# Rewriting the order of the steps of a two-stage graph network on every engine

## The chip, the cores and the metric

The kernel runs on one core of a Trainium2 chip. The metric is the time of one execution on the device in microseconds (us). The engines of the core are named as the profile names them: PE (TensorE, matmuls), DVE (VectorE), ACT (ScalarE), POOL (GpSimd) and SP (SyncE, whose queue issues most of the DMAs).

## What is computed

32 graphs of 256 nodes with 384 features pass through two parts, each with a residual and a layer norm.

```python
# part 1: two layers, then x = layernorm(x + h)
u = h @ h.T / sqrt(384); a = softmax(u)
delta = a * adj; attn = delta / (delta.sum(-1) + 1e-10)
ctx = (attn * upper) @ hl + diag(attn) * hs + (attn * lower) @ hr   # hl, hs, hr = h @ W.T + b
h = relu(normalised(ctx) * g + beta)
# part 2: 12 heads of 32, then x = layernorm(x + out)
scores = where(adj > 0, q @ k.T / sqrt(32) + beta * adj, -9e15)
out = softmax(scores) @ v
```

## The kernel before

A graph is called a batch, and its 256 nodes are two tiles of 128 partitions. The work on one batch is cut into named steps of four stages. Stage A is layer 1 (`turn_x`, `a_scores`, `a_mask`, `a_proj`, `a_turn`, `a_mix`, `h_norm`, `h_apply`), stage B is layer 2 and the first norm (`turn_h`, `b_...`), stage C is the attention (`turn_y`, `q`, `k`, `v`, `scores`, `weights`, `attend`), stage D is the residual and the last norm (`c_sum` to `c_store`). The stages of four successive batches are interleaved: iteration t of the loop does stage A of batch t, B of t-1, C of t-2 and D of t-3. A step's suffix is its part: `a_proj.0` to `.5` are six projections (left, self and right weights for two tiles), `scores.0` to `.11` are the twelve heads in the order of `HEADS`.

The order of the steps is written out by hand for each engine in the table `ORDER` (lines 46 to 77). "-1" behind a step says that it belongs to the batch of one iteration earlier. Each engine runs its list from left to right, iteration after iteration, and a step waits on semaphores for what it needs. So an engine that waits holds up all that stands behind in its list.

The steps that the change moves most, with their lines:

- Every matmul of PE goes through the helper of line 383; the three kinds of transposes have lines of their own (x L390, h L400, y L411). The transposes of x, h and y share one PSUM bank, `bank_t`: `turn_y.1` waits until `turn_y.0` was read by ACT (high part, L584) and DVE (low part, L755). Projections, q, k and v share the two banks `bank_w`; q.2 waits for DVE's part of q.0 (L863), and so on alternately.
- `a_scores` and `b_scores` fill `bank_u` (L383); DVE reduces it (L764), ACT takes the exponential (L596), DVE masks it with `adj_in` (L774).
- The attention of one head: PE `scores.k` into one of two banks `bank_s`; DVE masks and takes the minimum (L883); ACT takes the exponential (L682); ACT and DVE in the step `weights.k` write the high and the low half in fp16 into `halves[:, k % 2]` (L690, L888); SP transposes this by DMA into `pT[:, k % 2]` (L355); PE `attend.k` multiplies by v into `bank_o`; DVE normalises every two heads (L898, L899).
- SP's `q_stack.r` and `k_stack.r` (L313) copy a quarter of the heads' q and k, three DMAs each; `scores` needs them: heads of quarter 0 first, of quarter 1 from scores.3, of quarter 2 from scores.6, of quarter 3 from scores.9. `a_x`, `b_x`, `a_adj`, `b_adj`, `c_adj` load x and the adjacency into one buffer each.
- POOL does `q.0` (the mask's bias, L966 to L971), `q.2` (L976), `b_apply` (L984, L987), `c_sum` (L994, L998), `v` (L1005, L1007) and the triangular cuts of `a_turn` and `b_turn` (L955).

ACT's step `weights.k` waits for the transpose of two heads earlier, since it writes the half that the transpose reads:

```python
def weights(t, k):
    s = t - 2
    act.wait_ge(s_prob, NT * (NH * s + k + 1))
    wait(act, s_pt[k % 2], 16 * (NH // 2 * s + k // 2))
```

SP's issues it when DVE has written the low half:

```python
    sp.wait_ge(s_pt_lo, NH * s + k + 1)
    wait(sp, s_pv, NH * s + k - 1)
    sp.dma_start_transpose(pT[:, k % 2, :, :], halves[:, k % 2, :, :, :].rearrange("p i a s -> p (i a s)")
```

Of the kernel before, what the change touches and what calls it, by code (L numbers as in the profile page):

```python
# [44 lines left out]

ORDER = {
    "pe": """
        a_proj.2-1 scores.7-1 a_proj.3-1 attend.4-1 a_proj.4-1 a_proj.5-1 attend.5-1 scores.8-1 scores.9-1
        turn_y.0-1 turn_y.1-1 a_mix.0-1 turn_y.2-1 attend.6-1 scores.10-1 a_mix.1-1 attend.7-1 q.0 q.1
        scores.11-1 attend.8-1 q.2 k.0 attend.9-1 turn_h.0 k.1 k.2 turn_h.1 v.0 turn_h.2 v.1 attend.10-1  # L50
        turn_x.0 attend.11-1 b_scores.0 turn_x.1 scores.0 scores.1 b_proj.0 b_proj.1 turn_x.2 b_proj.2
        scores.2 b_proj.3 b_turn.0 b_proj.4 b_proj.5 scores.3 scores.4 a_scores.0 b_mix.0 attend.0 scores.5
        attend.1 b_mix.1 a_proj.0 a_proj.1 attend.2 a_turn.0 scores.6 attend.3""",
    "act": """
        a_proj.2-1 scores.7-1 weights.6-1 a_proj.3-1 b_norm2.0-1 a_proj.4-1 weights.7-1 b_out.0-1 a_proj.5-1
        turn_y.0-1 scores.8-1 turn_y.1-1 weights.8-1 scores.9-1 turn_y.2-1 weights.9-1 scores.10-1 q.0
        h_norm.0 q.1 weights.10-1 h_apply.0 q.2 scores.11-1 k.0 weights.11-1 turn_h.0 k.1 k.2 turn_h.1
        turn_h.2 v.0 turn_x.0 v.1 turn_x.1 scores.0 b_proj.0 weights.0 b_scores.0 b_proj.1 scores.1 weights.1
        turn_x.2 b_proj.2 b_proj.3 scores.2 weights.2 b_turn.0 c_norm.0 b_proj.4 b_proj.5 c_apply.0 c_store.0
        scores.3 weights.3 a_scores.0 scores.4 b_norm.0 weights.4 a_proj.0 b_apply.0 a_proj.1 scores.5  # L60
        weights.5 a_turn.0 scores.6""",
    "dve": """
        scores.7-1 b_resid.0-1 b_resid.1-1 b_norm2.0-1 weights.6-1 b_out.0-1 a_turn.0-1 weights.7-1 a_proj.4-1
        scores.8-1 a_proj.5-1 turn_y.0-1 attend.5-1 scores.9-1 turn_y.1-1 weights.8-1 a_mix.0-1 scores.10-1
        turn_y.2-1 weights.9-1 a_mix.1-1 h_norm.0 attend.7-1 q.0 h_apply.0 q.1 scores.11-1 weights.10-1 q.2
        k.0 weights.11-1 turn_h.0 k.1 attend.9-1 k.2 turn_h.1 turn_h.2 attend.11-1 turn_x.0 v.0 scores.0 v.1
        b_scores.0 turn_x.1 b_proj.0 weights.0 scores.1 b_proj.1 b_mask.0 scores.2 c_stat.1 weights.1 c_stat.0
        c_norm.0 turn_x.2 weights.2 b_turn.0 c_apply.0 scores.3 b_proj.4 b_proj.5 scores.4 a_scores.0
        weights.3 b_mix.0 a_mask.0 b_mix.1 b_norm.0 attend.1 b_apply.0 weights.4 scores.5 a_proj.0 a_proj.1
        attend.3 weights.5 scores.6""",  # L70
    "pool": """
        b_apply.0-1 a_turn.0-1 q.0 v.0 c_sum.0 v.1 b_turn.0 q.2""",
    "sp": """
        weights.6-1 a_x.0 weights.7-1 weights.8-1 c_adj.0 weights.9-1 weights.10-1 weights.11-1 q_stack.0
        k_stack.0 k_stack.3 b_adj.0 q_stack.1 q_stack.2 weights.0 k_stack.1 b_x.0 weights.1 a_adj.0 k_stack.2
        weights.2 weights.3 q_stack.3 weights.4 weights.5""",
}

SPLITS = {
# [14 lines left out]
def schedule(engine, t, batches):  # L94

    steps = []
    for word in ORDER[engine].split():
        step, _, late = word.partition("-")
        name, k = step.split(".")
        if name in STAGE_D:  # L100
            stage = 3
        elif name in STAGE_C:
            stage = 2
        else:
            stage = 0 if name.startswith("a_") or name == "turn_x" else 1
        at = t - int(late or 0)
        if 0 <= at - stage < batches:
            steps.append((name, int(k), at))
    return steps


def graph_attention_kernel(nc, x, adj, wl, ws, wr, bl, bs, br, ln_w, ln_b,
# [15 lines left out]
    with ExitStack() as ctx:  # L128
# [153 lines left out]
        def pipeline(eng, order, body):  # L282

            latest = max(int(word.partition("-")[2] or 0) for word in ORDER[order].split())
            anchors = SPLITS.get(order, "").split()
            for t in range(NB + 3 + latest):
                todo = []
                for name, k, at in schedule(order, t, NB):
                    if order == "pe" and (name, k, at) in (("b_proj", 0, 1), ("q", 0, 2)):
                        todo.append(("split", at, t))  # L290
                    if order == "pool" and (name, k, at) == ("q", 0, 2):
                        todo.append(("split", at, t))
                    todo.append((name, k, at))
                    if order == "dve" and (name, k, at) == ("turn_x", 2, 0):
                        todo.append(("constants", 0, t))
                    for piece, anchor in enumerate(anchors):
                        if anchor == f"{name}.{k}" and at == (0, 0, 1)[piece // BATCH]:
                            todo.append(("split", piece, t))
                body(t, todo)
# [5 lines left out]
        def _(sp):  # L305
# [65 lines left out]
            def body_and_weights(t, todo):  # L371
                run(steps, todo)
                for n in {0: (0, 1)}.get(t, ()):
                    load(n)

            pipeline(sp, "sp", body_and_weights)
            sp.wait_ge(s_out, 16 * NB)


        @block.tensor  # L380
        def _(pe):
# [164 lines left out]
            }  # L546
            pe.wait_ge(s_pool_c, 5)
            pipeline(pe, "pe", lambda t, todo: run(steps, todo))


        @block.scalar
        def _(act):
# [132 lines left out]
            def weights(t, k):  # L685
# [14 lines left out]
                "q": lambda t, k: qk(t, 0, k), "k": lambda t, k: qk(t, 1, k), "v": v, "scores": scores, "weights": weights,  # L700
            }
            pipeline(act, "act", lambda t, todo: run(steps, todo))


# [339 lines left out]
```

## Time and profile before

| what | value |
|---|---|
| median of 3 runs | 1868.86 us (1865.9 to 1870.3) |
| the profiled execution | 1870.3 us, span 1868.6 us |
| PE busy | 1733.6 us (93%) |
| DVE busy | 1555.1 us (83%) |
| ACT busy | 1267.5 us (68%) |
| POOL busy | 652.8 us (35%) |
| mean granted clock of TensorE | 0.975 |
| SP's queue (q1), share of the 16 DMA engines | 61.3% |

The span runs from the first to the last instruction and the execution's own time lies 1.7 us above it. Busy times are unions over the span; matmuls are pipelined, so a busy PE is not a PE at its peak. Between about 115 and 1755 us the iterations repeat, and the rows below come from one of them, shortly after 900 us.

### The profile page before, as it was taken

To read this page: it belongs to the slowest core of one execution; us is meant where nothing else is said; L and a number is where in the kernel's file an instruction comes from. 1 tells how busy PE (TensorE), PEld (TensorE's weight loads), DVE (VectorE), ACT (ScalarE), POOL (GpSimd) and SP (SyncE) were. 2 spreads that over 40 slices of the span, in tenths; PEclk is the share of its full clock that TensorE was granted. 3 is DMA by queue.
4 is the path that set the end of the run, shared out by engine and by line. 5 is a ranking of instruction groups with operands and counts; after the bars stand their busy time and mean duration, and the time that the engine had idled before them with its cause. 6 is when DMAs were issued, how large, how long until landed. Compare 5 with 4: busy or idle time off the path is not lost.

```text
span 1868.6 us, 39870 instructions
## 1 busy us (share of the span) xinstructions
PE 1733.6 (93%) x13120; PEld 1634.6 (87%) x13120; DVE 1555.1 (83%) x5383; ACT 1267.5 (68%) x3036; POOL 652.8 (35%) x777
## 2 busy tenths in 40 slices
PE   4899999999999999999999999999999999999963
PEld 4799989999999999998999999999999989999852
DVE  4578888988888988888898888899888889888864
ACT  3466767676776767676777677776767677776743
POOL 1223333344333334343234433333433333343431
PEclk9899999999999999999999999999999999999975
DMA  5047666666666666676667666666666666676655
GB/s 155 29 105 145 131 132 132 144 141 140 143 132 132 132 144 134 147 144 120 133 137 144 141 143 128 131 136 143 139 143 140 124 131 137 141 142 146 125 105 109
DMA packets 550036, 247.65 MB, mean 133 GB/s; under 512 B 423100, under 2 KB 549832, under 8 KB 549832
## 3 DMA queue, kind: packets, MB, share of 16 engines
q1 hardware_dynamic: 538928, 231.91, 61.3%
q10 hardware_dynamic: 10904, 13.20, 2.0%
q8 instruction: 106, 1.74, 0.4%
q14 instruction: 98, 0.80, 0.1%
HBM read 56.25 MB, written 12.58 MB: 37 GB/s over the span
## 4 chain that ended last, share of the span: by engine, by line
PE 62%; DVE 22%; ACT 8%; issue 3%; DMA 2%; POOL 1%; SPq 0%; ACTq 0%; DVEq 0%; POOLq 0%
PE bank_w L383 33%; PE bank_m L383 10%; PE bank_u L383 7%; PE bank_o L383 4%; DVE halves L888 4%; PE bank_s L383 4%; DVE bank_s L883 3%; ACT normed L631 2%; DVE stats_y L849 2%; DMA pT<-halves 2%; ACT bank_s L682 2%; DVE normed L846 2%; PE bank_t L400 2%; DVE hlrl L790 2%; ACT halves L690 2%
## 5 line engine op out<-in xcount | busy, mean ns | idle before, releaser
L682 ACT ACTIVATE bank_s<-bank_s,hmin 128x256 f32<-128x256 f32 x768 | 311.2, 445 | 127.3 <-DVE hmin L883 111.7
L883 DVE CUSTOM_DVE_ANT_0 bank_s<-bank_s,bias_adj 128x256 f32<-128x256 f32 x768 | 308.2, 446 | 40.9 <-PE bank_s L383 40.5
L888 DVE TENSOR_TENSOR halves<-bank_s,halves 128x512 f16<-128x512 f32 x384 | 262.5, 684 | 31.4 <-ACT halves L690 28.6
L690 ACT ACTIVATE halves<-bank_s 128x512 f16<-128x512 f32 x384 | 228.9, 596 | 10.8 <-DMA pT<-halves 6.3
L383 PE MATMUL bank_w<-w_graph0h,hT_ach 128*128 128x384 f32 x576 | 201.6, 350 | 10.5 <-DVE w_graph0l L743 5.8
L383 PE MATMUL bank_w<-w_graph1h,hT_bh 128*128 128x384 f32 x576 | 200.0, 347 | 0.0
L383 PE MATMUL bank_o<-v_parts,pT 128*128 128x99 bf16 (+1 forms) x3072 | 187.3, 205 | 13.2 <-DMA pT<-halves 10.0
L383 PE MATMUL bank_w<-w_graph0l,hT_ach 128*128 128x384 f32 x576 | 195.6, 340 | 0.0
L383 PE MATMUL bank_w<-w_graph0h,hT_acl 128*128 128x384 f32 x576 | 195.3, 339 | 0.0
L383 PE MATMUL bank_w<-w_graph1l,hT_bh 128*128 128x384 f32 x576 | 195.0, 339 | 0.0
L383 PE MATMUL bank_w<-w_graph1h,hT_bl 128*128 128x384 f32 x576 | 194.6, 338 | 0.0
L383 PEld LDWEIGHTS bank_o<-v_parts,pT 128*128 128x128 f16 x3072 | 140.3, 99 | 52.3 <-issue 31.7
L383 PE MATMUL bank_s<-k_st,q_st 96*128 96x256 f32 x768 | 160.7, 311 | 26.0 <-DVE halves L888 14.2
L966 POOL TENSOR_SCALAR v_rest<-adj_in 128x512 f32<-128x512 f32 x32 | 61.8, 1930 | 338.1 <-issue 284.9
L383 PE MATMUL bank_w<-hT_ach,w_qkvh 128*128 128x256 f32 x576 | 173.5, 301 | 1.2 <-DVE hT_acl L755 0.7
L955 POOL TENSOR_SCALAR_AFFINE_SELECT uph<-attTh 128x256 fp32r<-128x256 f32 x64 | 26.4, 413 | 392.8 <-DVE attTl L795 392.8
L383 PE MATMUL bank_w<-hT_acl,w_qkvh 128*128 128x256 f32 x576 | 162.2, 282 | 0.0
L383 PE MATMUL bank_w<-hT_ach,w_qkvl 128*128 128x256 f32 x576 | 162.1, 281 | 0.0
L984 POOL TENSOR_TENSOR normed<-normed,g_row 128x384 f32<-128x384 f32 x64 | 63.4, 1010 | 270.2 <-ACT normed L631 270.2
L383 PEld LDWEIGHTS bank_s<-k_st,q_st 96*128 96x128 f32 x768 | 116.8, 194 | 42.6 <-DVE halves L888 25.5
L611 ACT ACTIVATE hlrh<-bank_w 128x384 fp32r<-128x384 f32 x256 | 124.3, 486 | 43.5 <-PE bank_w L383 41.2
L790 DVE TENSOR_TENSOR hlrl<-bank_w,hlrh 128x384 fp32r<-128x384 f32 x256 | 137.5, 551 | 8.5 <-ACT hlrh L611 8.0
(177 smaller groups left out, 5328.5 us busy)
## 6 DMA issues: line engine op xcount, KB each, us to landing
x_in<-in_x SPq DMA_DIRECT2D x64, 384.0 KB, 3.7
adj_in<-in_adj SPq DMA_DIRECT2D x96, 256.0 KB, 3.6
q_st<-qk_hi SPq DMA_DIRECT2D x256, 96.0 KB, 2.3
k_st<-qk_hi SPq DMA_DIRECT2D x256, 96.0 KB, 2.2
q_st<-qk_lo SPq DMA_DIRECT2D x128, 96.0 KB, 2.2
k_st<-qk_lo SPq DMA_DIRECT2D x128, 96.0 KB, 2.2
out<-result ACTq DMA_DIRECT2D x32, 384.0 KB, 2.6
pT<-halves SPq DMA_TRANSPOSE x384, 3.2
```

Of the source, the lines that this page charges most:

```text
L383: return nc.tensor.matmul(dst, lhsT, rhs, start=start, stop=stop)
L400: last = nc.tensor.transpose(bank_t[:, i * P:(i + 1) * P], normed[:, i, k * P:(k + 1) * P], ident[:, :])
L611: nc.scalar.activation(hlr[0][:, i, m // 2, :], bank_w[i][:, 0:D], ACT.Copy).then_inc(s_proj_hi, 1)
L631: nc.scalar.activation(normed[:, i, :], mixed[:, i, :], ACT.Identity, bias=shift["b"][:, i:i + 1], scale=rstd["b"][:, i:i + 1]).then_inc(s ...
L682: nc.scalar.activation(bank[:, i * S:(i + 1) * S], bank[:, i * S:(i + 1) * S], ACT.Exp, bias=hmin[:, i, k:k + 1], scale=-1.0).then_inc(s_p ...
L690: nc.scalar.activation(halves[:, k % 2, :, 0, :], bank_s[k % 2][:, :].rearrange("p (i s) -> p i s", i=NT), ACT.Copy).then_inc(s_pt_hi, 1)
L790: ve.tensor_tensor(hlr[1][:, i, m // 2, :], bank_w[i][:, 0:D], hlr[0][:, i, m // 2, :], ALU.subtract).then_inc(s_proj_rd, 1)
L846: ve.scalar_tensor_tensor(normed[:, i, :], normed[:, i, :], 0.0, x_in[:, i, :], ALU.max, ALU.add).then_inc(s_resid, 1)
L883: ve.tensor_tensor_reduce(bank_s[k % 2][:, i * S:(i + 1) * S], bank_s[k % 2][:, i * S:(i + 1) * S], bias_adj[:, i, :], -SCALE, BIG, ALU.ad ...
L888: ve.tensor_tensor(halves[:, k % 2, :, 1, :], bank_s[k % 2][:, :].rearrange("p (i s) -> p i s", i=NT), halves[:, k % 2, :, 0, :], ALU.subtract
L966: gp.tensor_scalar(neg_adj[:, :, :], adj_in[:, :, :], 0.0, MASKED / SCALE, ALU.is_le, ALU.mult).then_inc(s_pool, 1)
L984: gp.tensor_tensor(normed[:, i, :], normed[:, i, :], g2_row[:, :], ALU.mult).then_inc(s_affine_mid, 1)
```

## The change

The table `ORDER` is rewritten for all five engines: the same steps, in another order. Most steps move by one or two places. Some that stood at the head of a list with "-1" now stand at its end without it. On SP, `k_stack.3` and `q_stack.3` move into the next iteration behind `weights.5`, and the stacks of quarters 1 and 2, the loads and the transposes of the first heads change places. On PE, `attend.5` and `scores.9` now stand between `turn_y.0` and `turn_y.1`. POOL does `c_sum` ahead of `v.0` and `b_turn` ahead of `v.1`. POOL's wait for the split weights of the third matrix is put at the head of iteration 2, where it stood directly ahead of `q.0` of batch 0.

```diff
--- before.py
+++ after.py
@@ -45,35 +45,35 @@
 
 ORDER = {
     "pe": """
-        a_proj.2-1 scores.7-1 a_proj.3-1 attend.4-1 a_proj.4-1 a_proj.5-1 attend.5-1 scores.8-1 scores.9-1
-        turn_y.0-1 turn_y.1-1 a_mix.0-1 turn_y.2-1 attend.6-1 scores.10-1 a_mix.1-1 attend.7-1 q.0 q.1
-        scores.11-1 attend.8-1 q.2 k.0 attend.9-1 turn_h.0 k.1 k.2 turn_h.1 v.0 turn_h.2 v.1 attend.10-1
-        turn_x.0 attend.11-1 b_scores.0 turn_x.1 scores.0 scores.1 b_proj.0 b_proj.1 turn_x.2 b_proj.2
-        scores.2 b_proj.3 b_turn.0 b_proj.4 b_proj.5 scores.3 scores.4 a_scores.0 b_mix.0 attend.0 scores.5
-        attend.1 b_mix.1 a_proj.0 a_proj.1 attend.2 a_turn.0 scores.6 attend.3""",
+        attend.4-1 a_proj.4-1 scores.8-1 a_proj.5-1 turn_y.0-1 attend.5-1 scores.9-1 turn_y.1-1 a_mix.0-1
+        attend.6-1 turn_y.2-1 attend.7-1 scores.10-1 a_mix.1-1 q.0 q.1 q.2 scores.11-1 k.0 attend.8-1
+        attend.9-1 turn_h.0 k.1 k.2 turn_h.1 v.0 turn_h.2 attend.10-1 v.1 turn_x.0 attend.11-1 b_scores.0
+        turn_x.1 scores.0 b_proj.0 scores.1 b_proj.1 b_proj.2 b_proj.3 b_turn.0 scores.2 turn_x.2 b_proj.4
+        scores.3 b_proj.5 a_scores.0 scores.4 b_mix.0 attend.0 scores.5 b_mix.1 attend.1 a_proj.0 a_proj.1
+        a_turn.0 attend.2 scores.6 attend.3 a_proj.2 scores.7 a_proj.3""",
     "act": """
-        a_proj.2-1 scores.7-1 weights.6-1 a_proj.3-1 b_norm2.0-1 a_proj.4-1 weights.7-1 b_out.0-1 a_proj.5-1
-        turn_y.0-1 scores.8-1 turn_y.1-1 weights.8-1 scores.9-1 turn_y.2-1 weights.9-1 scores.10-1 q.0
-        h_norm.0 q.1 weights.10-1 h_apply.0 q.2 scores.11-1 k.0 weights.11-1 turn_h.0 k.1 k.2 turn_h.1
-        turn_h.2 v.0 turn_x.0 v.1 turn_x.1 scores.0 b_proj.0 weights.0 b_scores.0 b_proj.1 scores.1 weights.1
-        turn_x.2 b_proj.2 b_proj.3 scores.2 weights.2 b_turn.0 c_norm.0 b_proj.4 b_proj.5 c_apply.0 c_store.0
-        scores.3 weights.3 a_scores.0 scores.4 b_norm.0 weights.4 a_proj.0 b_apply.0 a_proj.1 scores.5
-        weights.5 a_turn.0 scores.6""",
+        weights.7-1 a_proj.4-1 b_out.0-1 a_proj.5-1 turn_y.0-1 scores.8-1 turn_y.1-1 weights.8-1 scores.9-1
+        turn_y.2-1 weights.9-1 scores.10-1 q.0 h_norm.0 q.1 weights.10-1 q.2 h_apply.0 k.0 scores.11-1
+        turn_h.0 k.1 weights.11-1 turn_h.1 k.2 turn_h.2 turn_x.0 v.0 v.1 scores.0 b_proj.0 turn_x.1 weights.0
+        scores.1 b_proj.1 b_scores.0 weights.1 b_proj.2 b_turn.0 turn_x.2 b_proj.3 scores.2 b_proj.4 weights.2
+        c_norm.0 scores.3 b_proj.5 weights.3 a_scores.0 c_apply.0 c_store.0 scores.4 weights.4 b_norm.0
+        a_proj.0 b_apply.0 scores.5 weights.5 a_proj.1 scores.6 weights.6 a_turn.0 a_proj.2 scores.7 a_proj.3
+        b_norm2.0""",
     "dve": """
-        scores.7-1 b_resid.0-1 b_resid.1-1 b_norm2.0-1 weights.6-1 b_out.0-1 a_turn.0-1 weights.7-1 a_proj.4-1
-        scores.8-1 a_proj.5-1 turn_y.0-1 attend.5-1 scores.9-1 turn_y.1-1 weights.8-1 a_mix.0-1 scores.10-1
-        turn_y.2-1 weights.9-1 a_mix.1-1 h_norm.0 attend.7-1 q.0 h_apply.0 q.1 scores.11-1 weights.10-1 q.2
-        k.0 weights.11-1 turn_h.0 k.1 attend.9-1 k.2 turn_h.1 turn_h.2 attend.11-1 turn_x.0 v.0 scores.0 v.1
-        b_scores.0 turn_x.1 b_proj.0 weights.0 scores.1 b_proj.1 b_mask.0 scores.2 c_stat.1 weights.1 c_stat.0
-        c_norm.0 turn_x.2 weights.2 b_turn.0 c_apply.0 scores.3 b_proj.4 b_proj.5 scores.4 a_scores.0
-        weights.3 b_mix.0 a_mask.0 b_mix.1 b_norm.0 attend.1 b_apply.0 weights.4 scores.5 a_proj.0 a_proj.1
-        attend.3 weights.5 scores.6""",
+        scores.8-1 weights.7-1 a_proj.4-1 a_proj.5-1 turn_y.0-1 scores.9-1 attend.5-1 turn_y.1-1 weights.8-1
+        a_mix.0-1 scores.10-1 turn_y.2-1 weights.9-1 a_mix.1-1 h_norm.0 q.0 h_apply.0 q.1 attend.7-1
+        scores.11-1 q.2 weights.10-1 k.0 attend.9-1 turn_h.0 k.1 weights.11-1 turn_h.1 k.2 turn_h.2
+        attend.11-1 v.0 turn_x.0 scores.0 v.1 b_scores.0 scores.1 b_proj.0 turn_x.1 weights.0 b_proj.1
+        c_stat.0 b_mask.0 c_stat.1 scores.2 weights.1 c_norm.0 turn_x.2 b_turn.0 scores.3 weights.2 b_proj.4
+        c_apply.0 b_proj.5 weights.3 a_scores.0 scores.4 b_mix.0 a_mask.0 b_mix.1 b_norm.0 weights.4 b_apply.0
+        attend.1 scores.5 a_proj.0 scores.6 attend.3 weights.5 a_proj.1 scores.7 b_resid.0 b_resid.1 b_norm2.0
+        weights.6 b_out.0 a_turn.0""",
     "pool": """
-        b_apply.0-1 a_turn.0-1 q.0 v.0 c_sum.0 v.1 b_turn.0 q.2""",
+        q.0 c_sum.0 v.0 q.2 b_turn.0 v.1 b_apply.0 a_turn.0""",
     "sp": """
-        weights.6-1 a_x.0 weights.7-1 weights.8-1 c_adj.0 weights.9-1 weights.10-1 weights.11-1 q_stack.0
-        k_stack.0 k_stack.3 b_adj.0 q_stack.1 q_stack.2 weights.0 k_stack.1 b_x.0 weights.1 a_adj.0 k_stack.2
-        weights.2 weights.3 q_stack.3 weights.4 weights.5""",
+        weights.5-1 k_stack.3-1 q_stack.3-1 weights.6-1 a_x.0 weights.7-1 c_adj.0 weights.8-1 weights.9-1
+        weights.10-1 q_stack.0 weights.11-1 k_stack.0 k_stack.1 b_adj.0 weights.0 q_stack.1 k_stack.2 a_adj.0
+        weights.1 b_x.0 weights.2 q_stack.2 weights.3 weights.4""",
 }
 
 SPLITS = {
@@ -285,10 +285,10 @@
             anchors = SPLITS.get(order, "").split()
             for t in range(NB + 3 + latest):
                 todo = []
+                if order == "pool" and t == 2:
+                    todo.append(("split", t, t))
                 for name, k, at in schedule(order, t, NB):
                     if order == "pe" and (name, k, at) in (("b_proj", 0, 1), ("q", 0, 2)):
-                        todo.append(("split", at, t))
-                    if order == "pool" and (name, k, at) == ("q", 0, 2):
                         todo.append(("split", at, t))
                     todo.append((name, k, at))
                     if order == "dve" and (name, k, at) == ("turn_x", 2, 0):
```

## Rows read from the trace of the kernel before

**Rows 1.** Windows view, one stretch of 55 us: busy us (x instructions) per engine, PEclk, DMA.

```profile
900.00:955.00 55.00, 53.41 (x413) 50.68 (x412) 48.04 (x168) 39.11 (x94) 20.26 (x24) 1.00 0.65 138
```

**Rows 2.** Waits of PE, whole span: waited for, us in total, times, longest.

```profile
PE bank_t L411 <- DVE hT_acl L755: 43.5, 33, 1.6
```

**Rows 3.** Chain that ended last, one period: start us, us, what.

```profile
899.95 0.57 DVE mixed L801
...
915.04 0.34 DVE hT_acl L755
...
933.28 2.23 PE bank_u L383 x18
...
939.95 1.76 PE bank_w L383 x10
...
948.16 2.15 PE bank_u L383 x18
...
954.73 0.57 DVE mixed L801
```

**Rows 4.** Timeline of PE: start us, us, line, op [idle before, releaser].

```profile
915.52 0.30 PE L411 MATMUL bank_t<-ident,y_in 128*128 128x128 f32 x1 [1.34 <-DVE hT_acl L755]
...
922.41 0.41 PE L383 MATMUL bank_s<-k_st,q_st 96*128 96x256 f32 x2
...
922.97 0.36 PE L383 MATMUL bank_w<-hT_ach,w_qkvh 128*128 128x256 f32 x1
...
935.49 0.72 PE L383 MATMUL bank_s<-k_st,q_st 96*128 96x256 f32 x4
```

**Rows 5.** Timeline of DVE in the same period.

```profile
902.44 0.16 DVE L814 SCALAR_TENSOR_TENSOR pairs<-pairs 128x2 f32<-128x2 f32 x1
...
936.01 0.43 DVE L883 CUSTOM_DVE_ANT_0 bank_s<-bank_s,bias_adj 128x256 f32<-128x256 f32 x1 [0.93 <-PE bank_s L383]
...
947.10 0.40 DVE L814 SCALAR_TENSOR_TENSOR pairs<-pairs 128x2 f32<-128x2 f32 x1
...
949.79 0.42 DVE L883 CUSTOM_DVE_ANT_0 bank_s<-bank_s,bias_adj 128x256 f32<-128x256 f32 x1
...
950.51 0.68 DVE L764 TENSOR_REDUCE pairs<-bank_u 128x2 f32<-128x512 f32 x1
...
951.49 0.69 DVE L888 TENSOR_TENSOR halves<-bank_s,halves 128x512 f16<-128x512 f32 x1
...
952.09 0.55 DVE L801 TENSOR_TENSOR mixed<-bank_m,self_part 128x384 f32<-128x384 f32 x1
```

**Rows 6.** Timeline of SP's queue: issue time us, us.

```profile
939.74 2.04 SPq L355 DMA_TRANSPOSE pT<-halves  x1
...
941.83 0.60 SPq L313 DMA_DIRECT2D k_st<-qk_hi  x1
...
943.77 0.60 SPq L343 DMA_DIRECT2D x_in<-in_x  x1
...
944.49 1.26 SPq L355 DMA_TRANSPOSE pT<-halves  x1
```

**Rows 7.** DMA view, transposes issued at 927.63, 920.46, 913.49, 944.49: us to landing.

```profile
pT<-halves SPq DMA_TRANSPOSE x1, 3.1
...
pT<-halves SPq DMA_TRANSPOSE x1, 3.5
...
pT<-halves SPq DMA_TRANSPOSE x1, 3.6
...
pT<-halves SPq DMA_TRANSPOSE x1, 4.2
```

**Rows 8.** Timeline of ACT: weights.3.

```profile
950.86 0.60 ACT L690 ACTIVATE halves<-bank_s 128x512 f16<-128x512 f32 x1
```

**Rows 9.** Timeline of POOL: the end of v.1 and the start of b_turn.

```profile
940.72 0.90 POOL L1007 TENSOR_TENSOR v_parts<-v_rest,v_parts 128x384 bf16<-128x384 f32 x1
...
947.07 0.41 POOL L955 TENSOR_SCALAR_AFFINE_SELECT uph<-attTh 128x256 fp32r<-128x256 f32 x1 [5.45 <-DVE attTl L795]
```


## The prediction

> **What bounds the kernel now.** I read the windows first. In a stretch of 55 us in the middle TensorE is busy 53.41 us and VectorE 48.04, at a granted clock of 1.00, the 2.4 GHz level [rows 1]. TensorE looks like the bound with 1.6 us to spare. The list of waits says where most of that lies: 43.5 us over 33 waits, at most 1.6 each, all the second turn of y waiting for VectorE [rows 2]. The chain of waits corrects the first view. It holds b_mix.1's addition at 899.95 and again at 954.73, so a period is 54.78 us. From a_scores' end (948.16 + 2.15 = 950.3) to the end of turn_y.0's subtraction (915.38 in the period shown) most of it runs over VectorE, for 19.8 us; from there to a_scores over TensorE [rows 3]. So the period is a loop of two parts, and what counts is (a) how late VectorE is when it gets to a_scores.0 and what it must do from there to turn_y.0, and (b) what TensorE does from turn_y.1 to a_scores.
>
> **The change part by part.** No instruction, tile or transfer is added or removed. Every engine's order is rewritten, and POOL's setup wait is moved.
>
> *Relabelled iterations.* Steps that stood with "-1" at the head of an order now stand without it at the tail (a_proj.2, scores.7, a_proj.3 on PE, and so on). An engine sees the same endless sequence: price 0. The setup wait on POOL stood ahead of q.0 of batch 0 and still does (b_apply and a_turn, which were ahead of it, now end the iteration before): price 0, and without that cover it would be paid once, not per batch.
>
> *Turns of y.* PE now does attend.5 and scores.9 between turn_y.0 and turn_y.1. Such a pair of steps costs 0.56 us (a scores and an attend step, 922.41 to 922.97 [rows 4]). Before, TensorE sat idle for 1.34 us ahead of turn_y.1 [rows 4]. If ScalarE and VectorE took turn_y.0 at once, 0.5 us per batch would be gained. But VectorE ends turn_y.0 at 915.38, 19.8 us into a stretch in which it had little idle, and the steps between b_mix.1 and turn_y.0 in the new VectorE order are the same 22 as before, only permuted. I walked them: weights.4 takes attend.1's place in the wait for ScalarE's root (both about 0.6), b_resid starts 0.07 earlier, everything after it adds up the same. Taken: -0.07; bounds 0 and -0.5.
>
> *q, k, v.* scores.11 and attend.8 filled the wait of q.2 for q.0's low part; they now stand behind q.2 or k.0. Bounds: 0 and a loss of 0.56 [rows 4]. attend.7 moves ahead of a_mix.1, into a wait of 0.15 there. turn_h.1, v.0 and v.1 then wait on ScalarE, which does scores.11 ahead of turn_h.0, but attend.10 has also moved into such a place. My walk has b_scores start within 0.1 of before. Taken: 0; bounds -0.2 and +0.5.
>
> *a_scores and scores.4.* VectorE had scores.4, a_scores.0, weights.3, b_mix.0; it now has weights.3, a_scores.0, scores.4, b_mix.0. So behind a_scores.0 stand 0.72 to 0.76 us (949.79 to 950.51 for one scores step) in place of 0.60 (951.49 to 952.09) [rows 5]. It is on the path: +0.16.
>
> *SyncE's queue, the part that decides.* Before, SP issued x_in, then weights.1, then a_adj and k_stack.2. Now it issues weights.0, q_stack.1, k_stack.2, a_adj and only then weights.1. SP needs 0.64 us for a plain issue and 1.94 for a stack (three of them, 941.83 to 943.77), 1.26 + 0.04 for a transpose, once 2.04 [rows 6], behind a long burst. When does weights.0 come? On VectorE it stands behind scores.1, b_proj.0 and turn_x.1, and on PE scores.1 now comes behind b_proj.0. PE: b_scores from 933.1 for 2.2, turn_x.1 and scores.0 0.4, b_proj.0 1.8 (a projection is 1.76 [rows 3]), so scores.1 at 937.6. VectorE takes a scores step 0.52 after it starts on PE (935.49 to 936.01 [rows 4, 5]): 938.1, plus scores.1 0.75, b_proj.0 0.47, turn_x.1 0.35: weights.0 at 939.7, done at 940.3. SP: weights.0 at 940.4, q_stack.1 941.7, k_stack.2 943.65, a_adj 945.6, weights.1 946.2, against 944.49 before [rows 6]. a_adj's own wait (b_mask) is over by then. Queued behind weights.1 are b_x, weights.2, q_stack.2: weights.2 is not wanted before 947, so no harm.
>
> Landing: transposes issued 927.63, 920.46, 913.49 and 944.49 landed 3.1, 3.5, 3.6 and 4.2 us later; the last three right behind a load of adj or x, the last with a stack ahead too [rows 7]. The new one has both ahead. I take the mean of those three, 3.77, and bounds 3.2 and 4.2. It lands at 950.0 (949.4 to 950.4).
>
> Who waits: ScalarE's weights.3 writes the same half of `halves` and waits for exactly this transpose (`s_pt[1]`). In the old order it ran at 950.86 [rows 8], long after. In the new one PE goes on from 937.6 with scores.1 to 3 (0.8), five projections (9.0), b_turn and turn_x.2 (0.5) and ends b_proj.5 at 947.9. ScalarE has scores.3 (0.8) and that copy (0.45) to do and is ready for weights.3 at 949.1, VectorE for its part at 949.9, behind b_proj.4, c_apply and b_proj.5. And a_scores.0 and all that follows stand behind it on VectorE. With landing at 950.0: ScalarE 950.04, VectorE 0.63 later (950.86 to 951.49 before [rows 5, 8]), done in 0.60: a_scores.0 starts on VectorE at 951.27, against 950.51 [rows 5]: +0.76. With the bounds of landing: +0.2 to +1.2. Without this wait: 0, as PE ends a_scores at 950.2 either way.
>
> On queues the Trainium skill ("DMA: Bandwidth & Descriptors", Queues, rings and completion order) says that all that SP issues runs over one row of rings whose descriptors are consumed in order. The rows from 3.1 to 4.2 agree in direction; by the rule alone one would keep the 4.2 of the fullest case, and the batch would cost +1.3, the upper bound, in place of +0.85.
>
> *POOL.* c_sum now comes ahead of v.0, q.2 and b_turn ahead of v.1. POOL is busy about 20 of 55 us [rows 1]. c_sum's result is wanted by c_stat about 5 us later. v.1 ends at about 950, and attend.0 wants it after b_mix.0, 952: hidden, 2 us of cover; past it attend.0 would be late one for one. But v.1 (0.53 + 0.90) now falls on VectorE's c_apply. In the old trace c_apply's small operations took 0.40 in place of 0.16 beside b_turn's select on POOL, the whole step 1.2 in place of 0.84 [rows 5, 9]. That price was paid before as well; 0 is taken, +0.4 is its bound and a rival. The Trainium skill ("SBUF — State Buffer", Who interferes with whom) has VectorE instructions with two SBUF inputs wait out a POOL instruction that reads SBUF; here each lost 0.24 beside a select of 0.41, and by that rule the wait could be all of v.1's 0.90; rival 3 would then give 1898 in place of 1884.
>
> *k_stack.3 and q_stack.3* go behind weights.5. Six issues, 3.9 us, stand ahead of weights.6, and scores.9 needs them. weights.5 at 907.0, the last issue 911.4, landed by 914: scores.9 is due on PE at 914.2 and VectorE wants it at 915.4. 0 with 1 us of cover. weights.6 goes out 0.7 late, wanted 2 us after it lands.
>
> *Ends.* Fill and drain keep the same steps. SP bursts are better spread in the drain; I take 0, bounds +-3 us in all.
>
> **Sum.** Per batch: +0.76 (SP) + 0.16 (scores.4) - 0.07 = +0.85 us. It is paid where weights.3 of one batch meets a_scores of another: iterations 2 to 31, 30 times: +25.5 us. The profiled execution took 1870.3 (span 1868.6), the median of the runs is 1868.9; 1870.3 + 25.5 = 1895.8 by the one, and the forecast against the median is 1894. With landing at 3.2 or 4.2 us the batch costs +0.3 to +1.3: 1879 to 1909.
>
> **Rivals.**
> 1. *The slot between the turns pays* (faster). For it: 43.5 us of waits are there to be had [rows 2]. Against: VectorE, not PE, is late there. It decides if VectorE reaches turn_y.0 within 0.45 us of PE's turn. Then 0.56 is filled each time and SP's wait doesn't bite: 30 x 0.55 = -16.5: 1852.
> 2. *Nothing moves.* weights.1 lands by 949.1, or ScalarE is later at weights.3 than I think, so the transpose is hidden as before; what is left is 30 x 0.09 = +3: 1872.
> 3. *POOL, not SP.* weights.1 lands in time, but v.1 holds up c_apply by 0.4, and weights.3 and a_scores with it: 30 x 0.49 = +15: 1884.
>
> **Chances.** Forecast 0.45, rival 1 0.26, rival 2 0.16, rival 3 0.13. My walk adds up some 200 steps, and an error of 0.3 us a batch is 9 us, hence no more than this for the first. Within 0.2% (3.7 us, about what a measurement of this kernel can tell from no change) lies rival 2: 0.16; slower 0.58, faster 0.26. The range takes in half of rival 1 and the forecast's upper bound: 1853 to 1910; the forecast's own is 1879 to 1909.
>
> **What would show it.** Right: on ScalarE a wait of L690 for the transpose of about 1 us per batch, that does not stand among the waits now; weights.1 issued about 1.7 us later against PE's a_scores; VectorE's reduction of bank_u about 1 us after PE's end; a period of 55.6. PE's idle time before turn_y.1 shrinks little in sum. Rival 1 shows as a period of 54.2 and a wait of 0.8 at turn_y.1; rival 3 as c_apply's small operations at 0.4 and more, with no wait for the transpose. It would be wrong if weights.0 leaves VectorE 1 us earlier than I walked, or if ScalarE is late at weights.3 for other reasons.

## The result, and the profile after

The changed kernel takes 1938.86 us (median of 4 runs, 1935.7 to 1940.65) against 1868.09 for the kernel before (4 runs, 1865.9 to 1870.3): a ratio of 1.0377, 95% interval 1.0357 to 1.0397. It is slower, as forecast, but by 70.8 us where 25.5 were forecast, and it lies outside the range. Over the 23 periods in the middle of the trace a period is 57.1 us on average where it was 55.0; so the loss is 2.1 us per batch, and not the 0.85 of the sum. (The two traces' spans are 64.4 us apart, 1933.0 against 1868.6: 23 x 2.08 = 48 us; the fill and the first batches are 6 us longer, the last batches and the drain 11.)

From the page of the kernel after: busy time, and the chain that ended last by engine and by line.

```profile
PE 1752.1 (91%) x13120; PEld 1639.3 (85%) x13120; DVE 1554.9 (80%) x5383; ACT 1260.2 (65%) x3036; POOL 650.5 (34%) x777
...
PE 43%; DVE 21%; DMA 21%; SPq 7%; ACT 4%; issue 3%; ACTq 0%; POOL 0%; DVEq 0%; POOLq 0%
PE bank_w L383 25%; DMA pT<-halves 20%; PE bank_u L383 5%; PE bank_o L383 4%; DVE bank_s L883 4%; SPq L313 4%; DVE halves L888 4%; PE bank_m L383 3%; PE bank_s L383 3%; SPq L355 2%; DVE mixed L801 2%; DVE pairs L764 1%; ACT halves L690 1%; DVE qk_lo L863 1%; DVE result L899 1%
```

The windows view of the same 55 us as [rows 1]:

```profile
900.00:955.00 55.00, 51.60 (x397) 48.59 (x396) 46.35 (x164) 36.88 (x91) 17.94 (x24) 1.00 0.62 131
```

No engine does more work: the instructions are the same in number, DVE and ACT are busy no longer than before over the span, the clock is the same, and TensorE has more idle time (3.4 us of 55 against 1.6). TensorE's busy time is 18.5 us longer over the span for the same 13120 matmuls; what part of the loss this is, no run shows. What is new stands in the chain. The transpose by DMA, `pT<-halves`, is 20% of it; before, all DMAs together were 2%. The chain no longer runs from VectorE to TensorE and back as in [rows 3], but through the DMA queue again and again. One period of it (start us, us, what):

```profile
900.23 4.82 DMA pT<-halves
905.11 0.47 PE bank_o L383 x8
...
917.71 0.60 SPq L348
918.41 3.57 DMA pT<-halves
922.06 0.60 ACT halves L690
922.69 0.69 DVE halves L888
923.38 0.61 DVE pairs L764
...
933.70 0.61 DVE halves L888
934.32 4.78 DMA pT<-halves
939.19 0.38 ACT halves L690
...
941.41 0.44 PE bank_t L411 x2
941.84 0.32 PE bank_o L383 x8
942.23 3.63 DMA pT<-halves
945.90 0.48 PE bank_o L383 x8
```

There are four transposes in it, and they hold two different engines. Two end in `bank_o`: TensorE stands at attend.11 (905.11) and at attend.7 (945.90) until its transpose lands. Two end in ACT's L690: ScalarE may not write the high half of weights.3 (922.06) and of weights.7 (939.19) before the transpose of two heads earlier has landed. The waits over the whole span (waited for, us, times, longest) say which of these is large. PE, PEld and ACT of the kernel after:

```profile
PE bank_o L383 <- DMA pT<-halves: 39.6, 46, 2.1
PE bank_m L383 <- DVE mixed L801: 23.2, 33, 1.6
PE bank_t L411 <- DVE hT_acl L755: 20.0, 30, 1.6
PE bank_o L383 <- DVE result L899: 18.8, 13, 3.6
...
PEld bank_o L383 <- DMA pT<-halves: 56.7, 63, 2.3
...
ACT halves L690 <- DMA pT<-halves: 116.3, 112, 3.7
```

The same rows of the kernel before:

```profile
PE bank_m L383 <- DVE mixed L801: 1.8, 3, 0.7
...
PE bank_o L383 <- DMA pT<-halves: 10.0, 9, 1.7
...
PE bank_o L383 <- DVE result L899: 3.2, 2, 2.4
...
ACT halves L690 <- DMA pT<-halves: 6.3, 7, 2.2
```

The turn_y.1 wait of [rows 2] did shrink, from 43.5 to 20.0 us. Others took its place: +29.6 for transposes at `attend`, +21.4 at b_mix behind VectorE, +15.6 at `attend` behind VectorE's reading of `bank_o`, and ScalarE's wait for transposes grew from 6 to 116 us.

Why is attend.7 late? The queue of SP in the changed kernel (issue time, us):

```profile
939.67 1.28 SPq L355 DMA_TRANSPOSE pT<-halves  x1
941.00 0.58 SPq L327 DMA_DIRECT2D x_in<-in_x  x1
942.23 1.24 SPq L355 DMA_TRANSPOSE pT<-halves  x1
```

and its PE timeline (last bracket: idle before it, and what ended that):

```profile
941.41 0.44 PE L411 MATMUL bank_t<-ident,y_in 128*128 128x128 f32 x2 [0.39 <-ACT y_in L638]
941.68 0.47 PE L383 MATMUL bank_o<-v_parts,pT 128*128 128x99 bf16 x8
941.98 0.48 PE L383 MATMUL bank_s<-k_st,q_st 96*128 96x256 f32 x2
...
945.90 0.48 PE L383 MATMUL bank_o<-v_parts,pT 128*128 128x99 bf16 x8 [0.46 <-DMA pT<-halves]
```

VectorE had written weights.7 at 941.4. SP issued its transpose only at 942.23, the moment attend.5 (941.68) let go of its half of `pT`: SP's second wait, `s_pv`, was the last to come. (Over the middle batches SP issues it 0.36 us after VectorE's write, in the median; the one shown is a long one.) Measured from b_mix.1's addition (899.95 before, 927.45 after), attend.5 comes 1.3 us later, since it stands behind turn_y.0 and so behind all that turn_y.0 waits for; weights.7 is issued 1.2 us later (14.78 against 13.54); and TensorE is at attend.7 2 us earlier, because it now stands ahead of scores.10 and a_mix.1. Before, attend.7 began 2.7 us after its transpose had landed, and attend.11 2.1 us (medians over the middle batches). After, both are 0.0: each begins the moment its transpose lands. At attend.7 TensorE is idle for this in nearly every batch, 0.5 us on average; at attend.11 mostly in every third batch, then for some 1.6 us. For attend.11 the transpose is issued behind q_stack.0's three DMAs (898.22 to 900.13, then 900.23), and a late landing on top of that (4.8 us) costs 1.60 us in one go.

### The profile page after: what moved, and what is told of

It is laid out like the page before. It is cut to its first block, busy times and chain, and to the rows that moved or that the text cites. A ratio compares the mean times of both kernels' runs of the same rounds, so it can differ in the third digit from the quotient of the medians.

```text
span 1933.0 us, 39870 instructions
## 1 busy us (share of the span) xinstructions
PE 1752.1 (91%) x13120; PEld 1639.3 (85%) x13120; DVE 1554.9 (80%) x5383; ACT 1260.2 (65%) x3036; POOL 650.5 (34%) x777
## 3 DMA queue, kind: packets, MB, share of 16 engines
q1 hardware_dynamic: 538928, 231.91, 57.2%
## 4 chain that ended last, share of the span: by engine, by line
PE 43%; DVE 21%; DMA 21%; SPq 7%; ACT 4%; issue 3%; ACTq 0%; POOL 0%; DVEq 0%; POOLq 0%
PE bank_w L383 25%; DMA pT<-halves 20%; PE bank_u L383 5%; PE bank_o L383 4%; DVE bank_s L883 4%; SPq L313 4%; DVE halves L888 4%; PE bank_m L383 3%; PE bank_s L383 3%; SPq L355 2%; DVE mixed L801 2%; DVE pairs L764 1%; ACT halves L690 1%; DVE qk_lo L863 1%; DVE result L899 1%
## 5 line engine op out<-in xcount | busy, mean ns | idle before, releaser
L690 ACT ACTIVATE halves<-bank_s 128x512 f16<-128x512 f32 x384 | 229.4, 597 | 118.1 <-DMA pT<-halves 116.3
L888 DVE TENSOR_TENSOR halves<-bank_s,halves 128x512 f16<-128x512 f32 x384 | 261.5, 681 | 30.5 <-ACT halves L690 29.6
L383 PE MATMUL bank_o<-v_parts,pT 128*128 128x99 bf16 (+1 forms) x3072 | 181.4, 204 | 59.2 <-DMA pT<-halves 39.6
L383 PE MATMUL bank_w<-w_graph0h,hT_ach 128*128 128x384 f32 x576 | 206.7, 359 | 6.7 <-DVE w_graph0l L743 5.4
L383 PE MATMUL bank_s<-k_st,q_st 96*128 96x256 f32 x768 | 178.2, 314 | 25.7 <-DVE halves L888 14.2
L383 PEld LDWEIGHTS bank_s<-k_st,q_st 96*128 96x128 f32 x768 | 123.6, 195 | 37.4 <-DVE halves L888 18.4
```

The costliest lines, as they stand in the source:

```text
L383: return nc.tensor.matmul(dst, lhsT, rhs, start=start, stop=stop)
L690: nc.scalar.activation(halves[:, k % 2, :, 0, :], bank_s[k % 2][:, :].rearrange("p (i s) -> p i s", i=NT), ACT.Copy).then_inc(s_pt_hi, 1)
L888: ve.tensor_tensor(halves[:, k % 2, :, 1, :], bank_s[k % 2][:, :].rearrange("p (i s) -> p i s", i=NT), halves[:, k % 2, :, 0, :], ALU.subtract
```

## The experiments

All ratios are to the kernel before on the same chip. Differences in us are between medians of absolute times; as some were taken on different chips, ratios give up to 3 us more (31 and 30 us where 28 is said of e9 and e5). The kernel before had medians of 1868.9 (e1 to e4), 1869.7 (e5 to e8), 1870.2 (e9 to e12), 1869.1 (e13 to e16) and 1870.3 us (e17, e18). "after" is the changed kernel, 1.0377. Each diff is cut to the steps moved; "-1" is left out.

### Which engine's order?

e1, the changed kernel with the SP list of before; e2, the kernel before with SP's new list.

```diff
-sp: weights.5 k_stack.3 q_stack.3 weights.6 ... weights.0 q_stack.1 k_stack.2 a_adj weights.1 b_x ...
+sp: the list of the kernel before          (e1; e2 is the reverse, in the kernel before)
```

> The changed kernel with SP's list put back to that of before, all other engines as changed. Theory A (the order of the DMA issues on SP is what costs: weights.1 behind a stack and a load, weights.11 behind q_stack.0, weights.6 behind two stacks): back to 1865 to 1885 us. Theory B (SP's transposes wait for PE's attend steps, which stand later on PE; SP's own order matters little): 1915 to 1940. Rival C (the new order of VectorE and ScalarE costs): 1915 to 1940 as well, told from B by the next kernels.

Measured: 1930.7 us, ratio 1.0322 (1.0305 to 1.0340).

> The kernel before with SP's new list alone. Theory A: 1915 to 1940, most of the loss is there. Theory B: 1868 to 1885, since PE's attend steps stand early. Rival C: 1868 to 1880.

Measured: 1894.4 us, ratio 1.0136 (1.0112 to 1.0160).

SP's new list alone costs the kernel before 25.5 us. But taking it out of the changed kernel gives back 8. In e2 ScalarE does not wait for weights.1 as the forecast has it (its wait for transposes is 13.0 us over the whole span):

```profile
PE bank_s L383 <- DMA q_st<-qk_hi: 23.9, 17, 4.0
...
ACT halves L690 <- DMA pT<-halves: 13.0, 22, 2.1
```

The first line is a wait that the kernel before has not got among its waits: 20 us of it are scores.9 waiting for q_stack.3, which the new SP list issues behind weights.5. The granted clock of e2 is lower too, 0.965 to 0.970 in its runs against 0.975 to 0.977.

e1's waits on TensorE suggest why so little came back:

```profile
PE bank_s L383 <- issue: 35.4, 44, 3.4
...
PE bank_o L383 <- DMA pT<-halves: 5.3, 3, 2.1
```

SP's old list takes away nearly all of TensorE's waits for transposes (39.6 to 5.3 us), and a new wait of much the same size stands before the scores steps, mostly scores.0 ("issue": the trace names nothing that ended it). So "the loss sits in SP's order" fell. The price that a step has beside the old orders of the other engines is not its price beside the new ones.

e3, the changed kernel with PE's list of before; e4, the kernel before with PE's new list.

```diff
-pe: attend.4 a_proj.4 scores.8 a_proj.5 turn_y.0 attend.5 scores.9 turn_y.1 ...
+pe: the list of the kernel before          (e3; e4 is the reverse, in the kernel before)
```

> The changed kernel with PE's list put back to that of before. Theory A: 1915 to 1945. Theory B: 1868 to 1895, since attend.1 and attend.5 stand early again and free their halves of pT. Rival C: 1920 to 1940.

Measured: 2117.2 us, ratio 1.1326 (1.1283 to 1.1369).

> The kernel before with PE's new list alone. Theory A: 1860 to 1885. Theory B: 1900 to 1940. Rival C: 1860 to 1880.

Measured: 1931.9 us, ratio 1.0333 (1.0317 to 1.0348).

Neither can be read as a part of the loss. In both, PE's order and the order in which ACT and DVE serve its banks no longer fit: e4 waits for other things than the changed kernel does (the low parts of q and k, the self part), and e3's granted clock is down at 0.943 to 0.952. These two swaps say only that the lists belong together, and I went on with exchanges small enough to keep the rest in step.

### Two buffers or more?

A transpose ties up a half of `halves` (ScalarE waits for it) and a half of `pT` (SP waits for `attend` of two heads earlier). More buffers take these two waits away without touching any order.

```diff
-        halves = sb("halves", [P, 2, NT, 2, S], F16)
-        pT = sb("pT", [P, 2, 4 * NT, P], F16)
+        halves = sb("halves", [P, 3, NT, 2, S], F16)   # index k % 3, semaphores s_pt[k % 4]
+        pT = sb("pT", [P, 3, 4 * NT, P], F16)
-                wait(sp, s_pv, NH * s + k - 1)
+                wait(sp, s_pv, NH * s + k - 2)
-                wait(act, s_pt[k % 2], 16 * (NH // 2 * s + k // 2))
+                n = NH * s + k - 3
+                wait(act, s_pt[n % 4], 16 * (n // 4 + 1))
```

That is e5 in the changed kernel and e6 in the kernel before. e7 has 4 of `pT` and 2 of `halves`, e8 has 2 of `pT` and 4 of `halves`, both in the changed kernel.

> The changed kernel with three buffers each for the transpose's source (halves) and its target (pT) in place of two; orders as changed. SP's issue of weights.k then waits for attend.k-3 in place of attend.k-2, and ScalarE's weights.k for the landing of weights.k-3. Theory D (buffers come back late: PE's attend steps stand later, SP issues later, ScalarE and PE wait): 1870 to 1895 us. Theory A (SP's own issue order): a part, 1890 to 1915, as ScalarE's weights.3 no longer waits for weights.1. Theory E (what costs is data that is really needed, attend.11 and attend.7 waiting for their own transpose, and VectorE's order): 1915 to 1935.

Measured: 1910.7 us, ratio 1.0216 (1.0196 to 1.0237).

> The kernel before with three buffers each. Its waits for the transpose are 0.06 us a batch, so theories D and A: within 5 us of 1869. If the late landings of single transposes cost there (some periods are 55.6 to 56.2 in place of 54.8): 1858 to 1866.

Measured: 1865.2 us (10 runs), ratio 0.9976 (0.9966 to 0.9985). The longer periods are gone: 54.9 us on average over the same 23, none above 55.3.

> The changed kernel with four buffers for the target pT, the source halves stays at two. Takes away SP's wait for PE's attend steps alone. Theory D, SP waiting for PE: 1880 to 1905. Theory A: 1925 to 1940, since weights.1 is held up by the issues ahead of it and not by attend. Theory E: 1920 to 1940.

Measured: 1929.8 us, ratio 1.0327 (1.0303 to 1.0351).

> The changed kernel with four buffers for the source halves, the target pT stays at two. Takes away ScalarE's waits for the landing (116 us in all) alone. Theory A, weights.3 behind weights.1: 1895 to 1915. Theory D: between, 1905 to 1930, since SP still waits for attend. Theory E: 1925 to 1940.

Measured: 1919.2 us, ratio 1.0262 (1.0245 to 1.0280).

e5 lies in the range of theory A and not of D, e7 in those of A and E, e8 in that of D: none of the three names the loss alone. The third buffers are worth 28 us in the changed kernel and 4.5 in the kernel before. So about 23 us of the loss are the return path of the buffers, the sources more (e8, -20 against the changed kernel) than the targets (e7, -9). But 41 us stay, and e5's waits show where. ScalarE's row for transposes is gone from its longest waits, and SP's own wait for `attend` fell from 388.9 to 99.7 us, yet on PE:

```profile
PE bank_o L383 <- DMA pT<-halves: 45.8, 49, 2.2
PE bank_t L411 <- DVE hT_acl L756: 18.7, 27, 1.6
```

TensorE's wait at `attend` is no smaller than the 39.6 after, though SP now issues weights.7's transpose 0.13 us after VectorE's write (median). So that wait is not one for a buffer. It is left to the place of `attend` in PE's list and of its transpose in SP's.

### The places of attend.5, .7 and .11

e9, the changed kernel, PE alone:

```diff
-pe: a_proj.5 turn_y.0 attend.5 scores.9 ...  turn_y.2 attend.7 scores.10 a_mix.1 q
+pe: a_proj.5 attend.5 turn_y.0 scores.9 ...  turn_y.2 scores.10 a_mix.1 attend.7 q
```

e10, the changed kernel, head 11 earlier on four engines:

```diff
-pe: q.1 q.2 scores.11 k.0                          +pe: q.1 scores.11 q.2 k.0
-act: q.2 h_apply k.0 scores.11 turn_h.0 k.1 weights.11   +act: h_apply q.2 scores.11 k.0 weights.11 turn_h.0 k.1
-dve: scores.11 q.2 weights.10 k.0 attend.9 turn_h.0 k.1 weights.11
+dve: scores.11 weights.10 q.2 k.0 weights.11 turn_h.0 k.1 attend.9
-sp: q_stack.0 weights.11                           +sp: weights.11 q_stack.0
```

e11 has both. e12 has both, and further: PE's attend.1 ahead of b_mix.1, SP's weights.1 and b_x ahead of a_adj and k_stack.2, k_stack.3 and q_stack.3 back to places ahead of weights.4.

> The changed kernel with two steps of PE back in their places of before: attend.5 ahead of turn_y.0 and attend.7 behind a_mix.1. Theory F (TensorE stands at attend.7 and attend.11 until their own transposes have landed; in the trace both start 0.0 us after the landing in every batch, against 2.7 and 2.0 us of slack before): the wait at attend.7 goes, about 0.7 to 0.9 us a batch, so 1910 to 1920, and attend.11 still waits. Rival (what is gained comes back at VectorE, which is late for turn_y): 1930 to 1940.

Measured: 1911.1 us, ratio 1.0211 (1.0192 to 1.0230).

> The changed kernel with the last head earlier, as before: scores.11 ahead of q.2 on PE, weights.11 ahead of turn_h.0 on ScalarE and VectorE, its transpose ahead of q_stack.0 on SP. Theory F: the wait at attend.11 goes, 0.6 to 1.0 us a batch, 1905 to 1920; attend.7 still waits. Rival: TensorE then waits elsewhere in q, k and v, 1930 to 1940.

Measured: 1933.5 us, ratio 1.0340 (1.0323 to 1.0357).

> Both of the two edits together. Theory F: 1880 to 1900; what is left is ScalarE's weights.3 waiting for weights.1 (0.85 us a batch). Rival: over 1915.

Measured: 1901.3 us, ratio 1.0169 (1.0154 to 1.0185).

> Both edits, attend.1 ahead of b_mix.1 on PE again, and on SP weights.1 straight behind q_stack.1 and the two stacks of quarter 3 where they stood before. POOL's order, and most of that of the other engines, stay new. Theory F with A: 1860 to 1880, the loss is gone though most of the new order is kept. Rival (the rest of the new order costs too): 1885 to 1905.

Measured: 1893.6 us, ratio 1.0128 (1.0113 to 1.0143).

Two steps of one engine's list are worth 28 us (e9). Its waits on PE and on ACT:

```profile
PE bank_o L383 <- DMA pT<-halves: 17.0, 14, 2.1
...
ACT halves L690 <- DMA pT<-halves: 114.1, 104, 3.6
```

PE's wait at `attend` falls from 39.6 to 17.0, and attend.7 again begins 1.6 us after the landing; ScalarE's waits stay as they were. The two steps were moved together, so their shares are not shown. e10 and e12 missed the ranges of theory F (1905 to 1920, 1860 to 1880), and e11 lies just above its own. Head 11 is worth 5 us alone and 10 beside e9: its transpose lands in good time again (attend.11 2.1 us later), but q and k then wait for VectorE in its place. With e12's further moves 1.0128 is left, and in it ScalarE still waits 83.5 us for transposes.

### Do the two add up?

e15 is e9 with the 3 buffers, e16 is e12 with them. e13 tests the term that the forecast was built on, in the changed kernel and on SP alone:

```diff
-sp: weights.0 q_stack.1 k_stack.2 a_adj weights.1 b_x weights.2
+sp: weights.0 q_stack.1 weights.1 b_x a_adj k_stack.2 weights.2
```

e14 puts the suspect order of `attend` into PE's list of the kernel before:

```diff
-pe: a_proj.5 attend.5 scores.8 scores.9 turn_y.0 turn_y.1 a_mix.0 turn_y.2 attend.6 scores.10 a_mix.1 attend.7
+pe: a_proj.5 scores.8 turn_y.0 attend.5 scores.9 turn_y.1 a_mix.0 attend.6 turn_y.2 attend.7 scores.10 a_mix.1
```

> The changed kernel with one exchange on SP: weights.1 (and b_x) ahead of a_adj and k_stack.2, as before. It tests the forecast's only term by itself. The forecast's theory: ScalarE's wait at weights.3 goes and 0.85 us a batch comes back, 25 us: 1909 to 1920. Theory F (TensorE waits at attend.7 and attend.11 set the period): under 10 us comes back, 1928 to 1940.

Measured: 1928.8 us, ratio 1.0319 (1.0302 to 1.0336).

> The kernel before with only PE changed, and there only the two moves that e9 undid: attend.5 between turn_y.0 and turn_y.1, attend.7 ahead of a_mix.1 (with attend.6 ahead of turn_y.2). Theory F: the same 0.9 us a batch is lost here as e9 gained, 1890 to 1905. Rival (the moves only hurt beside the other new orders): 1862 to 1878.

Measured: 1872.9 us (10 runs), ratio 1.0023 (1.0012 to 1.0033).

> e9 (attend.5 and attend.7 back) with three buffers for halves and pT. Theories F and D together: e9 gained 28 and e5 28; if they are different waits, 1880 to 1890; if they are one and the same wait, 1900 to 1912.

Measured: 1880.2 us, ratio 1.0061 (1.0044 to 1.0078).

> e12 with three buffers for halves and pT. In e12 ScalarE still waits 1.26 and 1.0 us a batch at weights.4 and weights.6 for the landing of weights.2 and weights.4, whose issue waits for attend.0 and attend.2. Theory D: these waits go, 1865 to 1880. Rival (the rest is VectorE's new order, 0.3 us a batch or more): 1882 to 1895.

Measured: 1872.6 us (10 runs), ratio 1.0030 (1.0015 to 1.0046).

e15 is 59 us below the changed kernel, and the parts gave 28 (e9) and 28 (e5). They add up, so they are two waits and not two views of one. Of the 70.8 us, 59 go with these two, and e16 brings it to 66 (some 4 of either are the buffers' own gain, e6). What is left of the change then is 1872.6 against 1865.2 for the kernel before with the same buffers (e6): 0.4% by the times, 0.5% by the ratios.

e13's waits on PE, and ACT's:

```profile
PE bank_o L383 <- DMA pT<-halves: 41.5, 48, 2.1
...
PE bank_m L383 <- DVE mixed L801: 7.6, 29, 1.0
...
ACT halves L690 <- DMA pT<-halves: 91.2, 93, 3.7
```

With weights.1 issued earlier, ScalarE's wait at weights.3 falls from 1.57 to 0.08 us per batch, and TensorE's wait for b_mix, behind the late a_scores, from 23.2 to 7.6 us. The time falls by 10 us, 0.33 per batch. ScalarE's next wait, at weights.4, grows from 0.73 to 1.30: most of what weights.3 no longer waits is waited there.

e14 was to show whether the new places of `attend` are enough for the loss. They are not: 4 us. In it attend.7 begins 0.2 us after its landing, just in time, and stays there. In the changed kernel the same places cost 28. The reading that fits both is that the place of `attend` takes the slack, and that something else (VectorE, SP) has to be late as well for it to cost; which of them it is was not tested.

### A shorter stretch on VectorE (a miss)

If the kernel before is a loop of VectorE's stretch (b_mix.1 to turn_y.0) and TensorE's (turn_y.1 to a_scores), then taking weights.7 out of the first, 0.6 us, should pay. e18 is e17 with the 3 buffers.

```diff
-dve: a_turn weights.7 a_proj.4 ... turn_y.0 attend.5 scores.9 turn_y.1 weights.8
+dve: a_turn a_proj.4 ... turn_y.0 weights.7 attend.5 turn_y.1 scores.9 weights.8
-pe: scores.8 scores.9 turn_y.0 turn_y.1 a_mix.0
+pe: scores.8 turn_y.0 turn_y.1 scores.9 a_mix.0
```

> The kernel before with VectorE's weights.7 moved behind turn_y.0 (0.6 us out of VectorE's stretch from a_scores.0 to turn_y.0), and scores.9 behind turn_y.1 on PE and VectorE, since it waits for weights.7. The view of the period as a loop over VectorE's stretch and TensorE's: up to 0.6 us a batch less, 1850 to 1862, if weights.7's transpose, now 0.6 later, still lands ahead of attend.7 (2.7 us of slack before). Rival (TensorE's attend.7 or scores.9 now waits instead): 1868 to 1880.

Measured: 1907.9 us, ratio 1.0210 (1.0190 to 1.0230).

> e17 with three buffers for halves and pT. If e17's loop view holds and late landings cost 4 us as in e6: 1844 to 1858, the fastest. Rival: 1864 to 1875.

Measured: 1906.7 us, ratio 1.0193 (1.0179 to 1.0207).

Slower by 2%. In e17's timeline of DVE the 0.6 us freed is spent in waiting for scores.8 from TensorE, and its windows view shows a lower granted clock than the 1.00 of [rows 1]:

```profile
932.57 0.43 DVE L883 CUSTOM_DVE_ANT_0 bank_s<-bank_s,bias_adj 128x256 f32<-128x256 f32 x1 [0.56 <-PE bank_s L383]
...
900.00:955.00 55.00, 53.10 (x398) 50.04 (x397) 47.02 (x165) 38.40 (x93) 18.64 (x22) 0.97 0.65 134
```

So the stretch did not get shorter, and part of the loss may be the clock (0.967 over the span against 0.975). Both runs missed their ranges and those of their rivals. This test neither confirms nor refutes the loop of two stretches; it stays open.

## Why the prediction was wrong

- **What bounds the kernel.** Read as a loop of VectorE and TensorE, from [rows 3]. It fitted the kernel before, but it left out the third party, the DMA queue. Before, ten of the twelve `attend`s began 2 us or more after their transpose had landed (2.7 at attend.7, 2.1 at attend.11; medians), and slack is in no chain and in no list of waits. The change used it up.
- **The new places of attend.5 and attend.7, taken as -0.07 and 0: the step that failed, with the buffers below.** The prediction priced the move of attend.5 by what stands on PE (0.56 us in a gap of 1.34) and attend.7's as "into a wait of 0.15". It did not ask when the transposes land that they wait for. Together they cost 28 us, 0.9 per batch (e9), as TensorE now comes to attend.7 before its transpose has landed. attend.5 also frees the buffer for which SP's issue of weights.7 waits (`s_pv` at NH*s + k - 1 is attend.(k-2)), but that is not where the 28 us come from: with that wait taken away TensorE's wait at `attend` stays (45.8 us in e5).
- **SyncE's queue, +0.76: mechanism right, size wrong.** weights.1 was issued 3.8 us ahead of PE's end of a_scores (918.41 and 922.23), where it had been 5.8 (944.49 [rows 6] and 950.3 [rows 3]): 2.0 us later, 1.7 forecast. ScalarE waited for it in weights.3, 1.57 us per batch. VectorE's reduction began 1.1 us after PE's end of a_scores (923.30 against 922.23), where "about 1 us" was forecast. Undone, it gave 0.33 per batch (e13), since weights.4 waits next. The prediction followed the stall only as far as a_scores. Its landing took 3.57 us, near the 3.77 taken; the rule of the Trainium skill that the prediction weighed ("DMA: Bandwidth & Descriptors", Queues, rings and completion order) pointed to the 4.2 of the fullest case, which the row does not reach.
- **Buffers at the other heads, not priced: the other half of the failed step.** ScalarE's waits at weights.4, .6, .7 and .9 (0.7, 0.8, 0.2 and 0.2 us per batch) are of the same kind as the one at weights.3, the only one in the sum. All of them and SP's wait for `attend` together cost 28 us (e5, which takes away the wait at weights.3 too), 20 of it by the sources alone (e8).
- **a_scores and scores.4, +0.16.** It did not show: from the start of VectorE's reduction to b_mix.0's addition 1.51 us passed (923.30 to 924.81 in the lines further down), where it was 1.58 (950.51 to 952.09 [rows 5]). It was not tested alone.
- **q, k, v, priced 0 with +0.5 as bound.** weights.11's later place and q_stack.0 ahead of it cost 5 to 10 us (e10, e11 against e9), 0.2 to 0.3 per batch: inside the bound.
- **k_stack.3 and q_stack.3, priced 0.** Not tested alone. In the timeline of after they hold weights.6 back until 939.67, while VectorE had it ready at 938.7. In e2, beside the old orders of the other engines, the "1 us of cover" was not there: TensorE waited 23.9 us in all for the q stack, 20 of them in scores.9. e12 undoes this with three other moves for 8 us in all.
- **Relabelling and POOL, priced 0.** POOL has 0% of the chain of after. c_apply did fall on v.1, as walked: one of its operations took 0.76 us where [rows 5] have 0.16 and 0.40:

```profile
921.01 0.76 DVE L815 SCALAR_TENSOR_TENSOR pairs<-pairs 128x2 f32<-128x2 f32 x1
...
922.69 0.69 DVE L888 TENSOR_TENSOR halves<-bank_s,halves 128x512 f16<-128x512 f32 x1 [0.19 <-ACT halves L690]
923.30 0.68 DVE L764 TENSOR_REDUCE pairs<-bank_u 128x2 f32<-128x512 f32 x1
...
924.81 0.55 DVE L801 TENSOR_TENSOR mixed<-bank_m,self_part 128x384 f32<-128x384 f32 x1
```

  POOL's v.1 ran from 920.85 to 921.75, and the operation ended with it. That is nearer to what the Trainium skill ("SBUF — State Buffer", Who interferes with whom) says, that the VectorE instruction waits out the whole of POOL's, than to the 0.24 lost beside a select. It cost nothing here, since VectorE then waited 0.19 for ScalarE's late weights.3 all the same. Relabelling was not tested alone.
- **Rival 1** expected 43.5 us of waits to be had. 23.5 of them did go, and came back at other places. e14, which fills the same slot in the kernel before, is 4 us slower and not 16.5 faster. **Rivals 2 and 3** had their conditions unmet: the transpose did not land in time.

The sum was right in sign because one of its terms was a loss of the right kind. Its size is not confirmed by e2: SP's new list alone costs 25.5 us, just what was forecast, but this is luck. It is so in the kernel with the other lists unchanged, and without the wait that the forecast rests on; its trace shows the wait of scores.9 and a lower clock instead.

## What to carry to other kernels

A step frees something as well as making something. Before moving it, list who waits for the buffer it lets go, on every queue, and measure from the trace how long before its use each hand-over arrives; that slack is what a reorder spends, and no wait or chain shows it until it is gone. Undoing one edit of many gives its price beside the others, not alone: the same SP list cost 25 us in one surrounding and 8 in the other, so price an edit in both. Where a transfer with a variable time lies between two engines, a third buffer removes the return half of its waits (0.9976 here, the fastest of all versions), but not the forward half, which only the order can.

## What was not expected of the hardware

A transpose of `halves` lands 3.2 us after its issue in the kernel before and 3.1 in the kernel after, in the middle of all, but about one in ten takes 4.3 us or more. Counted over the traces: of 36 such transposes in the kernel before, 32 overlap a packet of the queue "instruction" (q8) (between 1.2 us after the issue and 0.3 us before the landing), and of 41 in the kernel after, 39; without such a packet the median is 3.1 in both, with it 4.2 and 4.5. The DMA view from the issue at 906.86 to the landing in the kernel before:

```profile
q8 instruction: 1, 0.02, 1.9%
...
pT<-halves SPq DMA_TRANSPOSE x1, 4.4
```

and of the issue at 934.32 in the kernel after:

```profile
q8 instruction: 1, 0.02, 1.2%
...
pT<-halves SPq DMA_TRANSPOSE x1, 4.8
```

q8 carries 106 such packets over the span, some three per batch. With 2 us of slack a kernel notices little: most periods before are 54.8 us, some 55.6 to 56.2. In the changed kernel they go 58.0, 57.2, 55.8, 58.4, 57.0, 55.7 and so on, a cycle of three. That the packet is what delays the transpose is read from their coincidence; no run here changed the fetches alone.
